# Attention node stages of a two-layer graph network: where the offset is added, the order of the turns and of the bf16 parts

## What was changed

Only `gat_in` is changed; it is run for both layers.

1. The offset b is added by VectorE in all turns. In layer 1 one addition of 125x1280 stands ahead of each `rows_gcn`, and GpSimd has nothing to do in the stage. In layer 2 VectorE adds b to its scaled sums, and GpSimd keeps the multiplication alone.
2. In layer 2 turn 0 is weighed alone: `far(1)` stands behind `rows_gat(0)`, and ScalarE takes `exps(0)` ahead of `factors(1)`. In the loop `weigh(v+2)` stands ahead of `parts(v-1)`, and `factors(v+2)` right behind `exps(v+1)`.
3. The Relu is gone. `elu` is max(low - 1, rows), low being the exponential of the minimum with zero.
4. ScalarE does `copy(v+1)` right behind `take_linear(v)`, then `part2(v-1)`, and `part0(v)` at the head of the next turn. Within the parts VectorE makes r1 before m.
5. The parts of the last turn are made in two pieces, windows 0 to 2 (EARLY) and 3 to 4 (LATE). The first starts when three windows are taken.

```diff
                 def _(pool):
-                    pool.wait_ge(s_W, 64)
-                    for v in range(TURNS):
-                        if first:
-                            if v:
-                                pool.wait_ge(s_in[v], MOVED)
-                                nc.gpsimd.tensor_tensor(y[v][0:WN], y[v][0:WN], wide(b), ALU.add).then_inc(s_t2, 1)
-                        else:
+                    if not first:
+                        for v in range(TURNS):
                             pool.wait_ge(s_wts, v + 1)
                             if v:
                                 pool.wait_ge(s_t1, v)
                             nc.gpsimd.tensor_tensor(by_head(t2[0:WN]), by_head(xl(v)[:, :, 0:D]),
-                                                    fac[v % 2][0:WN, 1].unsqueeze(3).to_broadcast([WN, WU, 4, 64]), ALU.mult).then_inc(s_own_rows, 1)
-                            pool.wait_ge(s_own_rows, v + 1)
-                            nc.gpsimd.tensor_tensor(t2[0:WN], t2[0:WN], wide(b), ALU.add).then_inc(s_t2, 1)
+                                                    fac[v % 2][0:WN, 1].unsqueeze(3).to_broadcast([WN, WU, 4, 64]), ALU.mult).then_inc(s_t2, 1)
...
                         i = v % 2
+                        dve.wait_ge(s_in[v], MOVED)
                         if v == 0:
-                            dve.wait_ge(s_in[0], MOVED)
                             dve.wait_ge(s_W, 64)
-                            link(V.tensor_tensor(y[0][0:WN], y[0][0:WN], wide(b), ALU.add))
-                        else:
-                            dve.wait_ge(s_t2, v)
+                        link(V.tensor_tensor(y[v][0:WN], y[v][0:WN], wide(b), ALU.add))
...
                                              fac[i][0:WN, 0].unsqueeze(3).to_broadcast([WN, WU, 4, 64]), ALU.mult))
+                        link(V.tensor_tensor(t1[i][0:WN], t1[i][0:WN], wide(b), ALU.add))
                         dve.wait_ge(s_t2, v + 1)
...
                         V.scalar_tensor_tensor(out=y[i][0:WN], in0=low[0:WN], scalar=-1.0, in1=t1[i][0:WN], op0=ALU.add,
-                                               op1=ALU.add).then_inc(s_y, 1)
+                                               op1=ALU.max).then_inc(s_y, 1)
...
+                    def parts(v):
+                        if v:
+                            dve.wait_ge(s_p2, v)
+                        rest1(v)
+                        both_rows(v)
+                        own_logits(v)
+                        rest2(v)
+                        to_top(v)
+
+                    def last_parts(v):
+
+                        dve.wait_ge(s_p2, v)
+                        rest1(v, EARLY)
+                        rest2(v, EARLY)
+                        both_rows(v)
+                        rest1(v, LATE, 1)
+                        own_logits(v)
+                        rest2(v, LATE, 1)
+                        to_top(v)
...
                         far(0)
-                        far(1)
                         weigh(0)
                         rows_gat(0)
+                        far(1)
+                        elu(0)
                         weigh(1)
-                        elu(0)
                         for v in range(TURNS):
                             if v + 1 < TURNS:
                                 rows_gat(v + 1)
                                 if v + 2 < TURNS:
                                     far(v + 2)
                                 elu(v + 1)
+                            if v + 2 < TURNS:
+                                weigh(v + 2)
                             if v:
                                 parts(v - 1)
-                            if v + 2 < TURNS:
-                                weigh(v + 2)
-                        parts(TURNS - 1)
+                    last_parts(TURNS - 1)
...
-                        nc.scalar.activation(low[0:WN], low[0:WN], ACT.Exp)
-                        nc.scalar.activation(t1[v % 2][0:WN], t1[v % 2][0:WN], ACT.Relu).then_inc(s_elu, 1)
+                        nc.scalar.activation(low[0:WN], low[0:WN], ACT.Exp).then_inc(s_elu, 1)
...
                         factors(0)
+                        exps(0)
                         factors(1)
-                        exps(0)
+                    copy(0)
                     for v in range(TURNS):
                         ahead = v + 1 < TURNS
-                        copy(v)
+                        if v:
+                            part0(v - 1)
                         if ahead and first:
                             root_of(v + 1)
                         elif ahead:
                             exps(v + 1)
+                            if v + 2 < TURNS:
+                                factors(v + 2)
                         if v >= 2:
 
                             act.wait_ge(s_r1, v - 1)
                         take(v, (0, 1))
                         if ahead and first:
                             norm(v + 1)
-                        elif v + 2 < TURNS:
-                            factors(v + 2)
-                        if v:
+                        if ahead:
+                            take(v, (2, 3))
+                            if v:
+                                part1(v - 1)
+                            take(v, (4,))
+                            take_linear(v)
+                            copy(v + 1)
+                            if v:
+                                part2(v - 1)
+                        else:
                             part1(v - 1)
-                        take(v, (2, 3))
-                        if v:
+                            take(v, (2,))
                             part2(v - 1)
-                        take(v, (4,))
-                        take_linear(v)
-                        part0(v)
-                    part1(TURNS - 1)
-                    part2(TURNS - 1)
+                            part0(v, EARLY, EARLY.stop)
+                            take(v, (3,))
+                            part1(v, EARLY)
+                            take(v, (4,))
+                            take_linear(v)
+                            part0(v, LATE)
+                            part2(v, EARLY)
+                            part1(v, LATE, 1)
+                            part2(v, LATE, 1)
```

More of the change, by code:

```diff
@@ L1460, in gat_in @@
                 sem(t + n) for n in ("att8", "watt", "y", "T", "Tc", "mm", "taken", "part0", "r1", "part1", "r2", "part2", "m", "own"))
-            s_v, s_var, s_root, s_norm, s_far, s_fac, s_wts, s_t1, s_low, s_elu, s_t2, s_own_rows = (
-                sem(t + n) for n in ("steps", "var", "root", "norm", "far", "fac", "weights", "t1", "low", "elu", "t2", "own_rows"))
+            s_v, s_var, s_root, s_norm, s_far, s_fac, s_wts, s_t1, s_low, s_elu, s_t2 = (
+                sem(t + n) for n in ("steps", "var", "root", "norm", "far", "fac", "weights", "t1", "low", "elu", "t2"))
             s_in = [sem(t + f"in{i}") for i in range(TURNS)]
@@ L1465, in gat_in @@
             s_W = s_weights[layer]
+            EARLY, LATE = slice(0, 3), slice(3, WU)
             table = table_d[1 + layer]
```

41 lines of the change are left out of this document (21 added, 20 removed).

## The program it belongs to

```
x = layernorm(x + gcn_two_layers(x))
# gatv2_layer, twice; self loops are appended to the edges
xl = (x @ Wl).reshape(n_nodes, heads, ch)
xr = (x @ Wr).reshape(n_nodes, heads, ch)
e = leaky_relu(xl[src] + xr[dst], 0.2)
logits = einsum('ehc,hc->eh', e, att)
ex = exp(logits - segment_max(logits, dst)[dst])
alpha = ex / segment_sum(ex, dst)[dst]
out = segment_sum(alpha[:, :, None] * xl[src], dst) + bias
# between the two layers: h = elu(h);  at the end: layernorm(x + out)
```

## Where the time went without the edit

| | us |
|---|---|
| median of 3 runs | 4667.72 |
| lowest and highest | 4667.09, 4673.2 |
| the profiled execution | 4674.29 |
| its span, first to last instruction | 4672.5 |
| stage `gat_in(1)` in it | about 2204 to 2312 |
| stage `gat_in(2)` in it | about 3413 to 3540 |

### Its profile

How to read it: one execution, slowest core, us unless ns; L and a number is a source line. 1 busy time by engine, 2 the same in 40 slices (tenths; PEclk the granted TensorE clock), 3 DMA queues, 4 the chain that set the end, 5 groups by cost and what they waited for, 6 DMA issues and landing times. The chain is left out here.

```text
span 4672.5 us, 94838 instructions
## 1 busy us (share of the span) xinstructions
PE 3182.7 (68%) x15556; PEld 2384.7 (51%) x15557; DVE 3001.3 (64%) x8993; ACT 1859.1 (40%) x6063; POOL 3206.7 (69%) x3436
## 2 busy tenths in 40 slices
PE   4666666666556566565678777777765888888882
PEld 3544444445344444443356666666533666666662
DVE  6545455454333333333689999999955887787776
ACT  3222222223000000000469899998842444444444
POOL 4777777775777777776177777777525777777772
PEclk7788888888777877877889999999987999999996
DMA  4666666665333333334377777777624877887874
GB/s 149 194 190 191 191 191 191 191 192 151 109 105 104 104 104 104 104 104 104 96 202 232 228 225 224 228 226 224 187 76 135 231 223 225 225 228 223 229 222 123
DMA packets 469973, 816.08 MB, mean 175 GB/s; under 512 B 86369, under 2 KB 271578, under 8 KB 469786
## 3 DMA queue, kind: packets, MB, share of 16 engines
q0 software_dynamic: 156464, 429.23, 33.9%
q1 hardware_dynamic: 246010, 294.61, 21.0%
q10 hardware_dynamic: 67312, 90.51, 5.4%
HBM read 640.60 MB, written 173.40 MB: 174 GB/s over the span
## 5 line engine op out<-in xcount | busy, mean ns | idle before, releaser
L1009 POOL DMA_INDIRECT rows<-table_d,idx x3224 | 3068.9, 952 | 997.2 <-issue 918.1
L1185 PE MATMUL psum<-rows,selw 128*128 x3648 | 1206.7, 491 | 803.4 <-POOLq L1025 720.0
L1185 PEld LDWEIGHTS psum<-rows,selw 128*128 128x128 f32 x3648 | 855.0, 245 | 1080.7 <-issue 935.5
L2065 ACT ACTIVATE px<-rows,px 128x64 f32 (+1 forms) x4480 | 1265.9, 367 | 105.5 <-ACT px L2056 101.9
L2130 PE MATMUL psum<-px,ohf 128*128 128x264 f32 (+1 forms) x3648 | 949.5, 405 | 66.4 <-ACT px L2065 63.1
L1157 DVE TENSOR_TENSOR acc<-acc,psum 125x256 f32 x456 | 191.3, 419 | 1013.2 <-PE psum L1185 1012.6
L2130 PEld LDWEIGHTS psum<-px,ohf 128*128 128x128 f32 x3648 | 678.4, 196 | 202.5 <-issue 45.3
L2081 PE MATMUL psum<-xr,ohT 125*128 x5472 | 706.6, 281 | 60.3 <-DMA ohT<-ohT_d 35.0
L1897 DVE TENSOR_TENSOR m<-rows,psum 128x1024 f32<-128x1024 f32 x456 | 553.8, 1214 | 236.4 <-POOLq L1025 150.3
L2081 PEld LDWEIGHTS psum<-xr,ohT 125*128 125x128 bf16 x5472 | 541.9, 100 | 201.8 <-issue 75.1
L1146 DVE TENSOR_SCALAR selw<-iotaw,dst_t,w_t 128x128 f32 x1824 | 517.7, 359 | 180.5 <-issue 126.4
(11 more groups left out here) (319 smaller groups left out, 2038.2 us busy)
## 6 DMA issues: line engine op xcount, KB each, us to landing
ohf<-oh_d SPq DMA_DIRECT2D x456, 256.0 KB
oh_d<-ohfk ACTq DMA_DIRECT2D x228, 256.0 KB, 2.8
ohT<-ohT_d SPq DMA_DIRECT2D x456, 128.0 KB
rows<-table_d,idx POOLq DMA_INDIRECT x3224, 2.7
part_d<-part SPq DMA_DIRECT2D x228, 132.0 KB
part_d<-part SPq DMA_DIRECT2D x228, 129.0 KB
ohT_d<-ohTk ACTq DMA_DIRECT2D x228, 128.0 KB
flg<-flags_d SPq DMA_DIRECT2D x228, 40.0 KB
```

The lines of the kernel that those rows point to most:

```text
L1009: pool.indirect_dma_start(out=rows[0:n, s % RING, k, :], out_offset=None, in_=table, in_offset=bass.IndirectOffsetOnAxis(ap=idx[0:n, s // ...
L1185: last = nc.tensor.matmul(ps[g.pos % DEEP], sel[:, g.pos % DEEP, k, :], rows[:, bass.ds(r, 1), k, :].squeeze(1), start=k == 0, stop=k == K ...
L2065: last = nc.scalar.activation(px[:, i, k, h, 0:C], rows[:, bass.ds(r, 1), k, h * C:(h + 1) * C].squeeze(1), ACT.Copy, scale=px[:, i, k, h, ...
```

## A guess before measuring

The node stages were taken as bound by chains of waits between engines, no engine being full. Layer 1's 13.8 us plus layer 2's 22.1 gave 36 us, so 4667.7 becomes 4632 us (0.77% less), range 4623 to 4643.

## Timing with the edit

Run time went down by 0.76%.

| | before | after |
|---|---|---|
| median (us) | 4668.55 of 4 runs | 4634.37 of 4 runs |
| lowest and highest | 4667.09, 4673.2 | 4632.17, 4636.63 |
| the profiled execution, and its span | 4674.29, 4672.5 | 4635.22, 4633.4 |
| ratio of the runs, 95% interval | | 0.9924 (0.9912 to 0.9936) |

A forecast was written before the change was run, and what follows sets the result against it.

The forecast's parts named there:

- The first norm of layer 1: Layer 1 start: without GpSimd additions three small VectorE steps lose 7.1 us, so the first norm comes 7.0 us earlier.
- The edge: Layer 1, between TensorE's turns: with part0 behind the copies and part2 moved, the 4.09 us gap becomes 2.4.
- rival (b): Holds are shorter, or shorter edges keep TensorE at its upper clock: 5 us more gain, 4627 us; chance 0.13.
- VectorE's turn: Layer 1: 14.93 us plus a 1.53 us addition less about 1.7 of waits, 14.75 us, leading from turn 2 on.
- rival (a): ScalarE sits at roots or exponentials before takes; eight later turns give back about 1.2 us each: 4642 us; chance 0.15.
- the walk: Each engine's instruction list stepped through the five turns with forecast lengths; in layer 1 it held ScalarE waits of 2 to 4 us.
- The end of layer 1: Last parts in pieces win only 0.9 us more; the last part ends at 2297.0 instead of 2310.8, 13.8 us earlier.
- The last store: Layer 1's last table store starts 6.3 us ahead of the last part's end; 4.0 us landing plus under 1 issue, narrowly hidden.
- The start of layer 2: Without the wait for turn 1's loads, the Relu and GpSimd's second addition, y(0) is there 7.4 us earlier.
- The middle of layer 2: Turn of 20.13 us loses 5.26 and 1.25, gains 1.53 and 2.33: 17.5 us; L1565 of turn 4 comes 9.5 us earlier.
- The hold: Layer 2: GpSimd's multiplication falling into the parts blocks VectorE for 2.33 us, between 0 and 3.63.
- The end of layer 2: The 6.44 us wait shrinks to nothing, pieces shorten the end by about 1.3; last part ends 22.1 us earlier.

The follow-up runs named there:

- control_masked_b: The same kernel as control_masked, run again beside the kernel with layer 2 all on VectorE: 4638.18 us, 0.9921 of before; stages 93.45 and 101.05 us.
- part0_first: Kernel after, masked block number, with ScalarE making part 0 ahead of the next turn's copies again, both layers: 4645.16 us; stages 97.26 and 102.12 us.
- control_masked: Kernel after with only the block number masked in the edge passes, one more register step per block: 4637.59 us, 0.9926 of before; stages 91.88 and 101.30.

## Review

### Why the prediction was right, point by point

**The first norm of layer 1.** Forecast 7.0 us earlier, and turn 0's products began 7.56 earlier, counted from the stage's start. The cause was shown by an experiment: with GpSimd's additions the slow steps come back, and with its fills only the tensor-by-scalar ones do, each for at most one fill. What the sum left out is one more held step, L1410, 0.61 us before and 0.17 now: 7.1 + 0.44 = 7.5.

**The edge.** Forecast 2.4 us, measured 2.30. Forecast with it was that most turns would begin at the lower clock; in after turns 1 to 3 all kept the upper one (1.88 us). That is the clock half of rival (b), and it makes the middle of layer 1 better than forecast. The forecasts for turns 0 to 4 were 7.0, 8.2, 9.9, 11.2 and 12.9 us earlier, the trace has 7.6, 8.3, 11.8, 13.4 and 14.6.

**VectorE's turn.** Forecast 14.75 us, measured 14.80, with ScalarE held at the root by 2.05 and 3.35 us, the forecast's "2 to 4". This is rival (a)'s mechanism at the size at which the walk already held it; nothing of (a) came on top.

**The end of layer 1.** The last part ends 14.9 us earlier, forecast 13.8. Turn 4's products already began 1.7 us earlier than forecast, which goes with the clock in turn 1. Behind them 0.9 us more were forecast and only 0.3 came: from turn 4's first product to the last part's end it is 21.55 us, 21.83 before, although the first four products took 0.76 us less. With whole parts it is 22.91. So the pieces are worth 1.4 us, but they mostly repair what the new order costs at this end; where it costs that no run splits. The last store was forecast to be hidden narrowly, by 6.3 - 5 = 1.3 us; SyncE's wait for the others behind it makes it 2.0.

**The start of layer 2.** Forecast 7.4, measured 7.45: `far(1)`, the Relu and GpSimd's second addition, with the multiplication laid in series. The single steps were not all sized right. Undone alone, `far(1)` costs 5.0 us, not 3.9, since its order also lets go a multiplication beside `elu(0)`.

**The middle of layer 2.** Turn forecast 17.5 us, measured 17.41. The hold was taken at 2.33 between bounds of 0 and 3.63 and measured 2.01 to 2.14. Turns 0 to 4 were forecast 7.4, 8.7, 11.4, 17 and 20.7 earlier, and came 7.5, 7.6, 12.0, 17.2 and 21.1. Turn 1 is the miss, 1.1 us, and it is TensorE's clock in turn 0. The first products of turn 0 in after, TensorE's first step of turn 1, and, from the trace of before, the same first products:

```profile
3418.22 3.62 PE L1762 MATMUL psum<-Wlr,yT 128*125 128x512 f32 x4
...
3430.76 0.62 PE L1755 MATMUL psum<-ident,y 125*128 125x125 f32 x4
```

```profile
3445.13 2.48 PE L1730 MATMUL psum<-Wlr,yT 128*125 128x512 f32 x4
```

The edge gave 1.4 us (3.62 to 2.23), about what was forecast, and the slower turn 0 took 1.3 back. It isn't y(1), for VectorE has it ready at 3426.55, 4.2 us before TensorE turns to it. In control_masked_b, where turn 0's first four products took 2.68 us, turn 1's begin 8.7 us earlier than in before, the forecast's number.

One sentence was wrong while the sum was right: that `weigh(v+2)` ahead of the parts "is what moves the multiplication out of the way of L1568". With it undone the turn is still 17.41 us. What removed the wait for GpSimd is that b is no longer added there: put back, it brings the 5.3 us in the three turns in which the multiplication isn't ahead of the parts, and 1.04 a turn where it is. And the prediction held against rival (a) that "the float is enough in layer 2"; ScalarE nevertheless sits 2.97 us at the exponentials of turns 3 and 4 and the edges ahead of these turns' products are 4.4 and 4.7 us, against 2.3 for turn 2. Since VectorE's turn of 17.41 us sets the pace there, the turns came when forecast.

**The end of layer 2.** Forecast 22.1, measured 22.0. Against whole parts the pieces brought 2.3 us: 3.5 on the way behind the last take, less 1.2 for the later takes. But from turn 4's first product to the last part's end the stage gained only 0.8 us on before (20.5 to 19.65; 22.1 with whole parts), where 1.4 were forecast. That 22.0 stands so close to 22.1 is in part two misses that cancel, this one and turns that came 0.4 us earlier than forecast.

**What the parts are worth.** In layer 2 six edits were undone one at a time: the Relu 5.8 us, GpSimd's addition 7.3, `far(1)` 5.0, `weigh(v+2)` 0.9, `part0` 1.0, the pieces 2.3. They add up to 22.3, and the change gave 22.0. In layer 1 the three undone, 4.8, 3.8 and 1.4, add up to 10.0 of 14.9 us; the rest belongs to no single edit here. That r1 is made before m, and that `part2(v-1)` stands behind the copies, was undone in no run.

**The whole.** 36 us from the stages were forecast and 36.9 came in the profiled executions. The medians differ by 34.2, and the other stretches, at -4.3, -0.3 and +2.3 us between the two profiles, move by as much between kernels that don't differ there. That the median came within 2.4 us of the forecast is therefore partly luck; the stages, read by themselves, are the firmer agreement. Why edge pass 1 takes 1101 us in one execution and 1111 in another wasn't settled.

### What to carry to other kernels

Work given to GpSimd need not be free when VectorE has steps of its own to do beside it: look in the timeline for VectorE steps that end with a GpSimd instruction, and price the offload at VectorE's loss (here 2.0 to 2.1 us for a multiplication that it makes itself in 1.49). When a wait goes away with several edits, undo them one at a time before crediting one; here the edit that the prediction named as the lever was worth 0.9 us. Judge small edits by the length of their stage between two rows that all kernels share, since the total moved by more than the edit through passes that it didn't touch.

### What the runs showed of the hardware that was not expected

In these traces a GpSimd instruction that only writes (a fill of 1.22 us) held VectorE's tensor-by-scalar steps, up to 1.34 us for one of 0.29, but not its tensor-by-tensor ones, while one that reads held both, tiny steps of 0.17 us for up to 2.89. And the order of issue decides within hundredths: L1557, issued 0.06 us ahead of the multiplication, ran in full, and the next VectorE instruction, a moment behind, waited for all of it.

TensorE's clock at the head of a turn differed between executions of the same stage. In after and both controls turns 1 to 3 of layer 1, behind edges of 2.3 to 2.6 us in after, had their first four products in 1.88 us, the upper level. Behind the longer edges of part0_first two of four turns were at the lower (3.52 and 3.33 us), and turn 4, behind an edge of some 4 us, came at either: 1.88 us in control_masked, 2.65 in after and control_masked_b. One such turn is worth 0.8 to 1.6 us. Over all fourteen kernels and both layers there are 112 edges, from the end of a turn's last product to the next turn's first. Behind the 55 that took 2.2 to 2.6 us the first four products always took 1.88 us; behind the 57 of 3.0 us and more they did so in 15 cases and took 2.6 to 3.6 us in the others. So a shorter edge was worth more than its own length wherever TensorE led. Why the longer edges came out either way wasn't settled.
